# Softmax row sums: from ScalarE's accumulator to a VectorE reduction

**Profiler page.** How to read it: one execution, slowest core, us unless ns; L and a number is a source line. 1 busy time by engine, 2 the same in 40 slices (tenths; PEclk the granted TensorE clock), 3 DMA queues, 4 the chain that set the end, 5 groups by cost and what they waited for, 6 DMA issues and landing times.

```text
span 1741.2 us, 27196 instructions; the slowest of 8 cores (1729.6 to 1741.2 us)
## 1 busy us (share of the span) xinstructions
PE 1575.6 (90%) x9112; PEld 768.5 (44%) x9216; DVE 596.6 (34%) x1413; ACT 571.8 (33%) x1730; POOL 107.9 (6%) x127
## 2 busy tenths in 40 slices
PE   1596795899999996499999999999999999999998
PEld 1243353455555553244444444444444444444443
DVE  2324573567677677311111111121121121121211
ACT  1376483778788775111011011010010110110110
POOL 3101121211111000000000000000000000000000
PEclk9898798999999997799999999999999999999999
DMA  9949999984535523393210400300301201202001
GB/s 185 158 95 119 201 159 175 165 221 135 138 118 140 128 86 98 120 332 141 85 37 1 121 1 13 109 1 25 97 0 47 75 1 55 67 0 73 25 1 49
DMA packets 115558, 165.35 MB, mean 95 GB/s; under 512 B 71648, under 2 KB 71648, under 8 KB 113632
## 3 DMA queue, kind: packets, MB, share of 16 engines
q1 hardware_dynamic: 104288, 136.34, 27.3%
q0 software_dynamic: 11136, 27.27, 12.0%
HBM read 140.51 MB, written 69.21 MB: 120 GB/s over the span
## 4 chain that ended last, share of the span: by engine, by line
PE 57%; DMA 0%; SPq 0%; issue 0%; DVE 0%; DVEq 0%
PE pG L671 19%; PE pU L677 19%; PE pD L690 19%; DMA wgu_s<-d_wgu 0%; SPq L625 0%; DVE yt L722 0%; DVEq L721 0%; SPq L640 0%
## 5 line engine op out<-in xcount | busy, mean ns | idle before, releaser
L702 ACT ACTIVATE sg<-pG 128x512 bf16<-128x512 f32 x192 | 114.7, 598 | 834.6 <-PE pG L671 834.6
L671 PE MATMUL pG<-x2s,wgu_s 128*128 128x512 bf16 x1536 | 364.5, 380 | 14.5 <-DMA wgu_s<-d_wgu 14.5
L677 PE MATMUL pU<-x2s,wgu_s 128*128 128x512 bf16 x1536 | 363.2, 379 | 0.0
L690 PE MATMUL pD<-wd_s,hT 128*128 128x512 bf16 x1504 | 329.8, 379 | 1.7
L714 DVE SCALAR_TENSOR_TENSOR hT<-pU,sg 128x512 bf16<-128x512 f32 x192 | 132.8, 692 | 551.2 <-PE pU L677 551.2
L671 PEld LDWEIGHTS pG<-x2s,wgu_s 128*128 128x128 bf16 x1536 | 150.5, 98 | 196.7 <-issue 16.4
L677 PEld LDWEIGHTS pU<-x2s,wgu_s 128*128 128x128 bf16 x1536 | 150.5, 98 | 181.8 <-issue 1.0
L690 PEld LDWEIGHTS pD<-wd_s,hT 128*128 128x128 bf16 x1536 | 150.3, 98 | 181.2
L433 ACT ACTIVATE A<-pS,nmx 128x128 bf16<-128x128 f32 x512 | 180.3, 379 | 43.7 <-DVE nmx L492 36.8
L296 PE MATMUL pJ<-WvS,xnT 128*128 128x512 bf16 x496 | 127.5, 403 | 45.6 <-ACT Vn L407 35.8
L722 DVE SCALAR_TENSOR_TENSOR yt<-pD,yt 128x512 f32<-128x512 f32 x64 | 44.3, 692 | 287.2 <-PE pD L690 287.2
(11 more groups left out here) (42 smaller groups left out, 853.6 us busy)
## 6 DMA issues: line engine op xcount, KB each, us to landing
xt<-x SPq DMA_DIRECT2D x32, 512.0 KB, 8.5
xr<-x SPq DMA_DIRECT2D x32, 512.0 KB, 5.1
d_x<-xr SPq DMA_DIRECT2D x32, 512.0 KB, 4.7
yt<-d_x SPq DMA_DIRECT2D x32, 512.0 KB, 3.5
y<-yt SPq DMA_DIRECT2D x32, 512.0 KB, 3.7
d_wgu<-wgu POOLq DMA_DIRECT2D x24, 512.0 KB, 12.2
wgu_s<-d_wgu SPq DMA_DIRECT2D x24, 512.0 KB, 17.4
d_V<-Vn SPq DMA_DIRECT2D x64, 128.0 KB, 4.8
```

The source lines that it names most:

```text
L671: mm = t.matmul(pG[h % 2][:], wgu[:, h, 0, j * 128:(j + 1) * 128], x2[s % 2][:, :, j * 128:(j + 1) * 128], start=(j == 0), stop=(j == 7))
L677: mm = t.matmul(pU[h % 2][:], wgu[:, h, 1, j * 128:(j + 1) * 128], x2[s % 2][:, :, j * 128:(j + 1) * 128], start=(j == 0), stop=(j == 7))
L690: mm = t.matmul(pD[n % 4][:], hT[:, k, tb * 128:(tb + 1) * 128], wds[:, k, half * 512:(half + 1) * 512], start=(k == 0), stop=(k == 23))
L702: a.activation(sg[i % 2][:], pG[i % 2][:], AF.Silu, bias=0.0, scale=DEQ).then_inc(s_silu, 1)
```

**Timings so far.**

- median of three runs: 1743.99 us
- the profiled execution's own time: 1742.74 us
- its span on the slowest core (core 6): 1741.2 us
- TensorE busy over the span: 1575.6 us, 90%
- VectorE busy over the span: 596.6 us, 34%
- ScalarE busy over the span: 571.8 us, 33%
- TensorE, VectorE, ScalarE busy in 500 to 580 us: 78.5, 58.1, 66.1 of 80 us
- TensorE, VectorE, ScalarE busy in 660 to 740 us: 41.4, 46.7, 27.5 of 80 us
- granted clock of TensorE in these two stretches: 1.00 and 0.76 of full speed

**Task.**

```python
xn = _layernorm(x)
Q, K, V = (xn @ W.T).reshape(b, s, 16, 64)          # for Wq, Wk, Wv, each 1024x1024
scores = jnp.einsum('bshd,bstd->bsht', Q, K) / 8
attn = jax.nn.softmax(scores, axis=-1)              # a row has 16 scores
x = x + jnp.einsum('bsht,bstd->bshd', attn, V).reshape(b, s, 1024) @ Wfc.T
xn = _layernorm(x)
x = x + (silu(xn @ w_gate.T / 127) * (xn @ w_up.T / 127)) @ w_down.T / 127   # hidden 3072
```

**Modification.** The activation that makes the exponentials no longer accumulates its row sums. VectorE adds up a unit's eight tiles of bf16 exponentials in one reduction, waits for that reduction's result, and then takes the reciprocals. The sums have one buffer in place of two, and ScalarE no longer waits for the reciprocals of two units before.

```diff
-        sm = [sb(f"sm{i}", [128, 8], F32) for i in range(2)]
+        sm = sb("sm", [128, 8], F32)
...
+        s_sum = s_("sum")
...
                 def exps(u):
                     if u >= 2:
                         a.wait_ge(s_T, u - 1)
-                    if u >= 2:
-                        a.wait_ge(s_rc, u - 1)
                     for g in range(8):
                         if g % 4 == 0:
                             a.wait_ge(s_max, 2 * u + g // 4 + 1)
                         ex = a.activation(A[u % 2][:, g, :], pS[:, g, :], AF.Exp,
-                                          bias=nmx[u % 2][:, g:g + 1], scale=1.0,
-                                          accum_out=sm[u % 2][:, g:g + 1])
+                                          bias=nmx[u % 2][:, g:g + 1], scale=1.0)
                         if g % 4 == 3:
                             ex.then_inc(s_exp, 1)
...
                 def softmax(u):
                     v.wait_ge(s_exp, 2 * u + 2)
+                    v.tensor_reduce(sm[:], A[u % 2][:], AX.X, ALU.add).then_inc(s_sum, 1)
+                    v.wait_ge(s_sum, u + 1)
                     if u:
                         v.wait_ge(s_scl, u)
-                    v.reciprocal(rc[:], sm[u % 2][:]).then_inc(s_rc, 1)
+                    v.reciprocal(rc[:], sm[:]).then_inc(s_rc, 1)
                     v.wait_ge(s_rc, u + 1)
```

**Predicted.** TensorE was taken to bound the middle of the first phase, the maxima-to-transposes chain the last stage. Stalls of 7 us plus about 6 us there made 13 us, taken as 11: 1755 us, range 1742 to 1772 us.

**Outcome.** The kernel now needs 0.85% more time.

With the reduction the kernel takes 1760.4 us, against 1744.55 us before. The ratio is 1.0085, with a 95% interval of 1.0074 to 1.0096, so it is slower by 14.8 us (12.9 to 16.7). Some executions run with a lower clock on a part of the cores, with either kernel; they are left out of all ratios here, though not of these two medians.

The account below looks back on a forecast made before the run.

Parts of the forecast that it names:

- The main cause: Slots with two projection pieces: VectorE goes to the next maxima without idling, so delay adds up to some 3.7 us.
- The reduction's price: VectorE's added reduction over 1024 elements per row: estimated 1.25 us each, or 80 us over 64 units.
- ScalarE's saving: Eight accumulator reads of about 0.10 us fall away per unit, so its exponentials end some 0.8 us sooner.
- The last stage: Stage without projections: units lose 0.45 us if exponentials are waited for, 1.25 us if statistics hold VectorE; about 6 us.
- the stall in the slots with two pieces: TensorE stall left after the distance from scaling to transposes absorbs most delay: 1 us for each of seven stages, 7 us.
- its sum of 13 us: All terms together, 13 us, of which 11 us was taken because some stretches of the early stages wait for other things.

**Why the prediction was right.**

The forecast was 1755 us, a loss of 11 us; measured was 1760.4 us, a loss of 14.8 us by the ratio.

**The main cause was named.** In the three slots of a stage in which TensorE has two projection pieces, in place of three, VectorE has little idle time; in the first two it mostly went on to the next maxima without idling. There the reduction makes VectorE's program the pace, and TensorE's transposes wait for the scaled probabilities. Between two such maxima of stage 4 the distance went from 7.00 to 7.80 us. The delay adds up, as forecast, and behind the third slot the transposes wait 0.31 to 2.35 us in stages 3 to 6 on one core, against nothing or 0.23 us before. With the reduction in those 21 of 64 units alone the kernel was 9.8 us slower (4.7 to 14.7 us), and stages 3 to 6 took 284.1 us in place of 274.4 us. With it in the 35 units of the slots with three pieces the kernel took 0.9999 of the time before, and these stages 274.3 us.

**The reduction's price was right:** 1.25 us estimated from maxima of 0.685 us over half as many elements, 1.220 us measured. What was left out is that VectorE also waits 0.17 us for the sums before the reciprocals, 64 times, 10.8 us of its time. The Trainium skill, in "VectorE: DVE Perf Modes", section "The perf-mode tier table", has such a reduction at one and the same rate for bf16 and f32 in SBUF and for an operand in PSUM; the trace comes close to that, with 1.220 us for 1024 bf16 elements in SBUF and 0.679 us for 512 f32 elements in PSUM, 1.19 and 1.33 ns for each.

**ScalarE's saving was a little high:** about 0.8 us per unit was forecast, while the eight exponentials went from 2.81 to 2.18 us, or 0.63 us. More important, it is worth nothing by itself: without accumulator reads and without a reduction the kernel took 1.0005 of the time before. TensorE set the pace of the middle stages, and in the last stage the next maxima wait for scores that stand behind an output projection of TensorE (3.59 us there, and 3.32 us in the same unit before).

**The last stage came out near the forecast,** about 6 us against 3.6 us in it and 1.8 us at its end, but how much of that is its own reductions is open. The forecast counted 0.45 us for a unit that waits for the exponentials and 1.25 us for one with statistics, 1.7 us for a pair; a pair of units grew by 1.0 us (from 14.2 to 15.2 us, median of the cores). With the reduction only in the slots with two pieces, and so none in the last stage, that stage and the end still grew by 2.7 us. And TensorE's granted clock in the last stage was 0.74 after and 0.79 before. No run has the last stage's reductions alone.

**The mis-sized term** is the stall in the slots with two pieces. The forecast let the distance from scaling to transposes absorb most of some 3.7 us of delay and counted 1 us for each of seven stages, 7 us. In the four stages that can be read it was 1.5, 2.7, 0.5 and 3.3 us, or 2.0 us on average. The forecast also took 2 us off its sum of 13 us, since early stages wait for other things; the cores differ by more than that in those stages, so whether this was right can't be told.

**One effect was not foreseen, and it isn't the main cause.** The later scaling meets GpSimd's normalization in 49 of 64 units of core 0, against 7 before, and the scaling took 17.9 us longer in sum on this core. With GpSimd's normalization cut to 32 of 1024 columns in both kernels the change still cost 13.8 us of 14.8 us, with some 4 us of uncertainty, and 6.4 us of 8.0 us in stages 3 to 6. With the reduction in the slots with three pieces alone the scaling grew by 13.3 us and no loss could be measured.

**What to carry to other kernels.**

An engine's share of busy time over a stage doesn't say whether an added instruction fits. Count one slot of its program at a time: 35 instructions of 1.22 us cost nothing that could be measured where VectorE mostly had some 1.5 us idle before its next maxima, and 21 of them cost 9.8 us where it mostly had none there. Work taken from an engine that the critical path doesn't wait for brings nothing (ScalarE's activations got 41 us shorter in sum, and its accumulator reads fell away), and a saving on one engine may only lengthen the next one's wait. If such a reduction has to go onto VectorE, it belongs in the slots with idle time; there it cost nothing, but it gained nothing either (0.9999).

**What the runs showed of the hardware.**

VectorE's scaling can stand still while GpSimd's normalization runs. The timeline of the changed kernel from the middle of a scaling on, so that the last of its eight instructions stands alone:

```profile
546.41 1.21 POOL L567 TENSOR_SCALAR xn<-xt,nm,rs 128x1024 bf16<-128x1024 f32 x1 [8.68 <-ACT rs L383]
546.55 1.12 DVE L503 TENSOR_SCALAR A<-A,rc 128x128 bf16<-128x128 bf16 x1
```

One scaling instruction of about 0.25 us takes 1.12 us and ends 0.05 us after GpSimd's: it stands still for nearly the whole of the other. GpSimd's takes 1.21 us, about its mean before the change (1.20 us). With GpSimd's instruction cut to 32 columns the mean is 0.249 us again. The Trainium skill says this in "SBUF — State Buffer", section "Who interferes with whom": the two engines share a port pair under an exclusive lock, which VectorE's `tensor_scalar` can take in its 2-port modes, and the second to come blocks fully. The trace agrees, with VectorE's instruction starting 0.14 us after GpSimd's.

TensorE's output projection in the last stage takes 3.59 us for eight matmuls that take 1.89 us elsewhere. In that stretch (658.0 to 661.7 us of the kernel without accumulator reads and without a reduction) the granted clock is 0.50, the lower of the two levels, after TensorE had idled 2.24 us for a VectorE result; in the next unit (665.6 to 667.3 us) it is 1.00 again.
